# Grouped cross-attention: the lower half of a step's probabilities is made one step later, and the small jobs are dealt anew

## What was changed

In grouped attention VectorE makes the lower half of step n - 1 in step n, after the maximum, the small jobs and the inverse of n; the first step of a group is no longer treated apart, and the low transpose of n - 1 is issued ahead of the high one of n. The values' product begins in step 2u + 4 of unit u, not 2u + 3, and its result is taken a step later, with a drain of 5 steps for 4. Jobs are moved to earlier steps; the values get a third buffer, the turned queries one buffer for two, turned by pairs of heads. The context's four pieces are split from two steps ahead of the group in which their first keys and values are made. In the experts, the scale of the values (a sum, a transpose, a spread, a power) is worked out beside the first blocks and not ahead of them.

```diff
             for n in range(N + DRAIN + 1):          # VectorE
-                first_of_group = n % STEPS == 0
-                if n < N and not first_of_group:
+                if n < N:
                     largest(n)
                 if n:
                     for e in plan[n - 1]:
                         entry(e)
-                if n < N and first_of_group:
-                    largest(n)
                 if n < N:
                     invert(n)
-                    probs_low(n)
+                if 0 <= n - 1 < N:
+                    probs_low(n - 1)
...
             for n in range(N + DRAIN):              # SyncE
+                if 0 <= n - 1 < N:
+                    turn_probs(n - 1, LO, low)
                 if n < N:
                     turn_probs(n, HI, high)
-                    turn_probs(n, LO, low)
...
-        u, half = ((n - 3) // 2, 0) if n % 2 else (n // 2 - 2, 1)
+        u, half = n // 2 - 2, n % 2
         return [("weigh", (half, piece), u) for piece in range(2)] if 0 <= u < UNITS else []
...
             jobs = {
-                0: [("q", 0, to)],
-                1: [("q", 1, to), ("q_eps", 0, to)],
-                2: [("kv", 0, to), ("kv", 1, to)],
-                3: [("kv", 2, to), ("kv", 3, to), ("k_eps", 0, to)],
-                4: [("kv", 4, to), ("kv", 5, to)],
-                5: [("kv", 6, to), ("k_eps", 1, to), ("qT", 0, to), ("qT", 1, to)],
-                6: [("kT", 0, to), ("kT", 1, to)],
-                7: [("kT", 2, to), ("kT", 3, to)]}[s]
+                0: [("qT", 1, g), ("q", 0, to), ("kv", 0, to)],
+                1: [("q", 1, to), ("kv", 1, to), ("q_eps", 0, to)],
+                2: [("kv", 2, to), ("kv", 3, to), ("k_eps", 0, to)],
+                3: [("kv", 4, to), ("kv", 5, to)],
+                4: [("kv", 6, to), ("k_eps", 1, to), ("qT", 0, to)],
+                5: [("kT", 0, to), ("kT", 1, to)],
+                6: [("kT", 2, to), ("kT", 3, to)],
+                7: []}[s]
...
         row, at = divmod(g + 2, G)
         if at == 0 and row < B:
-            if s == 0:
+            if s in (6, 7):
+                jobs = [("enc", s - 6, row)] + jobs
+            if s == 6:
                 jobs = jobs + [("norm", 0, row)]
-            if s == 2:
-                jobs = [("xT", 0, row)] + jobs
+            if s == 7:
+                jobs = jobs + [("xT", 0, row)]
         row, at = divmod(g + 1, G)
-        if at == 0 and row < B and s < 4:
-            jobs = jobs + [("enc", (0, 1, 3, 2)[s], row)]
+        if at == 0 and 0 < row < B and s < 2:
+            jobs = [("enc", (3, 2)[s], row)] + jobs
...
-        qT = [sb(f"qT{i}", [P, 2, HG, S], F32R) for i in range(2)]
+        qT = sb("qT", [P, 2, HG, S], F32R)
-        v = [side.v, sb("v1", [P, 2, KT, DH], F16)]
+        v = [side.v] + [sb(f"v{i}", [P, 2, KT, DH], F16) for i in (1, 2)]
...
-                if n % 2 == 0 and 0 <= n // 2 - 2 < UNITS:      # ScalarE
-                    take_values(n // 2 - 2)
                 if n % 2 and 0 <= (n - 5) // 2 < UNITS:
-                    split_result((n - 5) // 2)
+                    take_values((n - 5) // 2)
+                if n % 2 == 0 and 0 <= n // 2 - 3 < UNITS:
+                    split_result(n // 2 - 3)
...
-                if s == 0:                                      # TensorE, scores
-                    pe.wait_ge(*emptied(("qT", QT - 1, g)))
+                if s in (0, STEPS // 2):
+                    pe.wait_ge(*emptied(("qT", 2 * s // STEPS, g)))
```

More of the change, by code:

```diff
@@ L906, in experts @@
     LAST_PIECE = 5
+    WEIGHTS_SQUARED, LARGEST_OF, SPREAD, BOUND_ROOT, SCALED = 0, 2, 3, 5, 6
     SPLITS_AFTER = 2
@@ L978, in experts @@
         dve_routed = sem("dve_routed")
-        EXPERTS, IN_BLOCK, EXPERT_ROW, TOKENS, ROW_LARGEST, LARGEST, BOUND, OUT_SCALE, KEY_SCALE = range(1, 10)
-        VALUE_W_SQUARED, TOP_EXPED = range(1, 3)
+        EXPERTS, IN_BLOCK, EXPERT_ROW, TOKENS, ROW_LARGEST, KEY_SCALE, LARGEST, BOUND, OUT_SCALE = range(1, 10)
+        TOP_EXPED, VALUE_W_SQUARED = range(1, 3)
         ROOT = 12
@@ L1009, in experts @@
         ps_token = ps_x[:, 0:SLOTS]
-        ps_w = ps_y[:, 0, :]
-        ps_largest = ps_y[0:1, 1, 0:P]
-        ps_spread = ps_g[:, 0, 0:1]
+        ps_w = ps_k[:, 0, :]
+        ps_largest = ps_k[0:1, 1, 0:P]
+        ps_spread = ps_k[:, 1, P:P + 1]
         block = ctx.enter_context(nc.Block())
@@ L1108, in _ @@
                 gather(j)
-            pool.wait_ge(dve_routed, BOUND)
-            nc.gpsimd.tensor_tensor(root[:, :], bound[:, :], half_power[:, 0:1], ALU.pow).then_inc(pool_ready, 1)
             for i in range(NBLK):
@@ L1113, in _ @@
                     gather(i + AHEAD)
+                if i == BOUND_ROOT:
+                    pool.wait_ge(dve_routed, BOUND)
+                    nc.gpsimd.tensor_tensor(root[:, :], bound[:, :], half_power[:, 0:1], ALU.pow).then_inc(pool_ready, 1)
                 if i - 1 in KEYS_SUMMED:
@@ L1137, in beside_high @@
                 if e[0] == "kv":
+                    act.wait_ge(dve_routed, OUT_SCALE)
                     at, top, src = side.kv_view(bank, e[1])
@@ L1146, in _ @@
             keys_values_high(0)
-            act.wait_ge(side.norm_in, 48)
-            nc.scalar.activation(value_w[:, :, :], value_w[:, :, :], ACT.Square).then_inc(act_routed, 1)
             for j in (0, 1, 3):
@@ L1184, in _ @@
                     beside_high(beside[i])
+                if i == WEIGHTS_SQUARED:
+                    act.wait_ge(side.norm_in, 48)
+                    nc.scalar.activation(value_w[:, :, :], value_w[:, :, :], ACT.Square).then_inc(act_routed, 1)
                 if i == LAST_PIECE:
@@ L1259, in _, with largest_values, value_bound, value_scales @@
             nc.vector.tensor_reduce(row_largest[:, :], routing.enc_squares[:, :], AX.X, ALU.max).then_inc(dve_routed, 1)
[L1260 to L1275, removed]
+            def largest_values():
+                dve.wait_ge(pe_routed, LARGEST_TURNED)
+                then(nc.vector.tensor_reduce(w_largest[:, :], ps_w, AX.X, ALU.max))
+                nc.vector.tensor_reduce(largest[:, :], ps_largest, AX.X, ALU.max).then_inc(dve_routed, 1)
+            def value_bound():
+                dve.wait_ge(pe_routed, LARGEST_SPREAD)
+                settled()
+                then(nc.vector.tensor_tensor(bound[:, :], ps_spread, w_largest[:, :], ALU.mult))
+                settled()
+                nc.vector.tensor_scalar(bound[:, :], bound[:, :], 1e-30, None, ALU.max).then_inc(dve_routed, 1)
+            def value_scales():
+                dve.wait_ge(pool_ready, ROOT)
+                then(nc.vector.tensor_scalar(side.v_scale[:, :], root[:, :], VALUE_TOP, None, ALU.mult))
+                settled()
+                then(nc.vector.reciprocal(bound[:, :], side.v_scale[:, :]))
+                settled()
+                nc.vector.tensor_scalar(side.out_scale[:, :], bound[:, :], 1.0 / PROBS_TOP, None, ALU.mult
+                                        ).then_inc(dve_routed, 1)
             def weights_low(j):
@@ L1327, in _ @@
                     weights_low(i + 1)
+                if i == LARGEST_OF:
+                    largest_values()
+                if i == BOUND_ROOT - 1:
+                    value_bound()
+                if i == SCALED:
+                    value_scales()
                 if i in beside:
@@ L1354, in _, with value_weights_summed, largest_spread @@
             mm.then_inc(pe_routed, 1)
[L1355 to L1364, removed]
+            pe.wait_ge(dve_routed, TOKENS)
+            def value_weights_summed():
+                pe.wait_ge(act_routed, VALUE_W_SQUARED)
+                pe.wait_ge(pool_ready, 8)
+                for c in range(DC):
+                    mm = nc.tensor.matmul(ps_w, ones[:, :], value_w[:, c, :], start=c == 0, stop=c == DC - 1)
+                mm.then_inc(pe_routed, 1)
+                pe.wait_ge(dve_routed, ROW_LARGEST)
+                nc.tensor.transpose(ps_largest, row_largest[:, :], eye[:, :]).then_inc(pe_routed, 1)
+            def largest_spread():
+                pe.wait_ge(dve_routed, LARGEST)
+                nc.tensor.matmul(ps_spread, ones[0:1, :], largest[:, :], start=True, stop=True).then_inc(pe_routed, 1)
             def beside_products(e):
@@ L1426, in _ @@
                     mm.then_inc(y_ready, 1)
+                if i == WEIGHTS_SQUARED + 1:
+                    value_weights_summed()
+                if i == SPREAD:
+                    largest_spread()
                 if i in beside:
@@ L1471, in grouped_attention @@
     pieces = [[range(0, 4), range(4, 7)], [range(7, 10), range(10, KT)]]
-    DRAIN = 4
+    DRAIN = 5
     COMBINE = {1: 2, 3: 3, 6: 4, 8: 5, 11: 6, 13: 7}
@@ L1490, in prepared @@
         if to == 1:
-            jobs = {2: [("q", 0, 1)], 3: [("q", 1, 1), ("q_eps", 0, 1)], 5: [("qT", 0, 1), ("qT", 1, 1)]}.get(s, [])
+            jobs = {2: [("q", 0, 1)], 3: [("q", 1, 1), ("q_eps", 0, 1)], 5: [("qT", 0, 1)]}.get(s, [])
         elif to < GROUPS:
```

(42 more changed lines are left out.)

## What the kernel has to compute

```python
def L1_xattn(h, ctx, Wq, Wk, Wv, Wo, qw, kw):        # h: layer norm of x; 16 heads, 4 key heads, 128 wide
    q = rms_norm((h @ Wq).reshape(B, S, 16, 128), qw)
    k = rms_norm((ctx @ Wk).reshape(B, 1601, 4, 128), kw)
    v = (ctx @ Wv).reshape(B, 1601, 4, 128)
    k, v = repeat(k, 4, axis=2), repeat(v, 4, axis=2)
    probs = softmax(einsum("bqhd,bkhd->bhqk", q, k) / 128 ** 0.5)
    return einsum("bhqk,bkhd->bqhd", probs, v).reshape(B, S, 2048) @ Wo

x = x + L0_xattn(layernorm(x), ctx)
x = x + L0_ffn(layernorm(x))            # experts
x = x + L1_xattn(layernorm(x), ctx)     # grouped attention
x = x + L1_ffn(layernorm(x))            # ternary weights, 8-bit activations
```

## Baseline

| what | value |
|---|---|
| median of 3 runs | 1729.36 us |
| the profiled execution's own time | 1723.86 us |
| its span | 1721.9 us |
| TensorE busy (matmul) | 1315.6 us, 76% |
| VectorE busy | 1265.1 us, 73% |
| ScalarE busy | 1004.1 us, 58% |
| GpSimd busy | 557.8 us, 32% |
| first and last exponential of grouped attention begin at | 464.5 and 1620.2 us |

### Profiler output for the unedited kernel

One profiled execution on the slowest core, in us unless ns is written; L12 is line 12 of the kernel. 1 busy time (PEld: TensorE's weight loads), 2 busy tenths in 40 slices (PEclk: granted clock), 3 DMA queues, 4 the chain that ended last, 5 costly groups with the idle time before them and its releaser, 6 DMA issues. The chain is left out here.

```text
span 1721.9 us, 24069 instructions
## 1 busy us (share of the span) xinstructions
PE 1315.6 (76%) x8423; PEld 1151.6 (67%) x8423; DVE 1265.1 (73%) x2252; ACT 1004.1 (58%) x1834; POOL 557.8 (32%) x419
## 2 busy tenths in 40 slices
PE   6898488888468688688878868887886879787645
PEld 5797277777357677577767757776775768676523
DVE  4666688887577877678778767877876787786457
ACT  4674277887355565556655655665665566565335
POOL 2342254432543322423223242322333332131034
PEclk9999599999789998899989889999998999998868
DMA  6141489996187565556566546665674556555510
GB/s 203 63 164 55 146 269 305 294 317 219 44 154 144 106 143 112 110 105 116 110 122 141 105 100 118 112 124 108 135 129 94 110 111 126 106 100 112 111 50 25
DMA packets 499696, 228.99 MB, mean 133 GB/s; under 512 B 441236, under 2 KB 479256, under 8 KB 499192
## 3 DMA queue, kind: packets, MB, share of 16 engines
q1 hardware_dynamic: 495016, 214.99, 54.2%
q0 software_dynamic: 4560, 12.46, 2.8%
HBM read 106.41 MB, written 11.93 MB: 69 GB/s over the span
## 5 line engine op out<-in xcount | busy, mean ns | idle before, releaser
L2066 DVE SCALAR_TENSOR_TENSOR ga_halves<-ga_probs,ga_inv_sum,ga_halves 128x1024 f16<-128x1024 f32 (+1 forms) x256 | 356.5, 1433 | 164.8 <-ACT ga_halves L1906 164.8
L1898 ACT ACTIVATE ga_probs<-ga_ps_s,ga_neg_max 128x1200 f32<-128x1200 f32 (+1 forms) x256 | 235.6, 926 | 368.8 <-DVE ga_neg_max L2051 368.8
L1906 ACT ACTIVATE ga_halves<-ga_probs,ga_inv_sum 128x1024 f16<-128x1024 f32 (+1 forms) x256 | 233.2, 958 | 83.2 <-DVE ga_inv_sum L2059 81.7
L1789 POOL TENSOR_TENSOR ga_oT<-ga_out_n,ga_oT 128x256 fp32r<-128x256 f32 x64 | 59.5, 930 | 499.0 <-ACT ga_oT L1922 499.0
L2093 PE MATMUL ga_ps_t<-side_w_kv,side_encT 128*128 128x256 f32 (+1 forms) x1170 | 165.9, 295 | 71.0 <-POOL side_encT L1755 37.6
L2093 PE MATMUL ga_ps_s<-side_kT,ga_qT 128*128 128x400 f32 (+1 forms) x768 | 176.9, 384 | 45.8 <-DVE side_kT L2026 24.4
L2046 DVE TENSOR_REDUCE ga_part_max<-ga_ps_s 128x1 f32<-128x1200 f32 x128 | 178.9, 1398 | 39.3 <-PE ga_ps_s L2093 39.1
L2093 PEld LDWEIGHTS ga_ps_t<-side_w_kv,side_encT 128*128 128x128 f32 (+1 forms) x1170 | 149.4, 192 | 79.3 <-issue 39.2
L2093 PE MATMUL ga_ps_s<-ga_kT,ga_qT 128*128 128x400 f32 (+1 forms) x768 | 169.2, 371 | 43.0 <-ACT ga_probs L1898 26.2
L2093 PEld LDWEIGHTS ga_ps_s<-side_kT,ga_qT 128*128 128x128 f32 x768 | 155.8, 213 | 53.8 <-DVE side_kT L2026 26.7
L2093 PEld LDWEIGHTS ga_ps_s<-ga_kT,ga_qT 128*128 128x128 f32 x768 | 147.4, 203 | 52.6 <-ACT ga_probs L1898 30.3
(11 more groups left out here) (294 smaller groups left out, 2509.3 us busy)
## 6 DMA issues: line engine op xcount, KB each, us to landing
ex_raw<-in_L_ffn_packed SPq DMA_DIRECT2D x63, 704.0 KB
side_w_q_raw<-in_L_xattn_Wq SPq DMA_DIRECT2D x16, 512.0 KB
side_w_q_raw<-in_L_xattn_Wo SPq DMA_DIRECT2D x16, 512.0 KB, 4.5
mix_y_rows<-ex_y SPq DMA_DIRECT2D x63, 128.0 KB
side_enc<-in_ctx_turned SPq DMA_DIRECT2D x12, 512.0 KB, 4.9
ca_keys<-in_ctx_turned SPq DMA_DIRECT2D x12, 464.0 KB, 5.9
ca_cache<-in_ctx SPq DMA_DIRECT2D x4, 1024.0 KB, 7.0
ga_pT<-ga_halves SPq DMA_TRANSPOSE x256
```

The costliest lines, as they stand in the source:

```text
L1789: nc.gpsimd.tensor_tensor(oT[:, h, LO, :], out_n[:, :], f32(oT[:, h, HI, :]), ALU.subtract).then_inc(out_lo, 1)
L1898: nc.scalar.activation(dst, src, ACT.Exp, bias=neg_max[:, n % 2:n % 2 + 1], accum_out=half_sum[:, n % 4, k:k + 1]).then_inc(exped, 1)
L1906: nc.scalar.activation(halves[n % 2][:, HI, a:z], probs[n % PB][:, a:z], ACT.Copy, scale=inv_sum[:, n % 2:n % 2 + 1]).then_inc(high, 1)
L2066: nc.vector.scalar_tensor_tensor(halves[n % 2][:, LO, a:z], probs[n % PB][:, a:z], inv_sum[:, n % 2:n % 2 + 1], halves[n % 2][:, HI, a:z], ...
```

## On the chip

New time over old: 0.8782, so faster.

The changed kernel takes 1518.6 us (median of 3 runs, 1516.65 to 1521.84), against 1729.36 us before: a ratio of 0.8782, 95% interval 0.8758 to 0.8807.

A forecast was written before the change was run, and what follows sets the result against it. A loop through VectorE and ScalarE, not one full engine, bounds grouped attention; 9.18 us a step falls to 8.0, 150 us over 127 steps. 1729 - 150 + 6 - 4 gives about 1581 us, between 1540 and 1640.

The forecast's parts named there:

- The loop and the main cause: In grouped attention, a VectorE-ScalarE loop sets the step; filling VectorE's wait for ScalarE's upper half saves 1.30 us a step.
- its old price: In grouped attention, the lower half stays on VectorE's path at 2 x 1.48 us a step.
- a TensorE that would be 94% busy: In grouped attention, TensorE needs 7.26 us a step, 94% busy at 7.7 us; 0.3 us a step added for that.
- The waits for scores: VectorE's score waits in grouped attention, 0.38 us a step; earlier context pieces and jobs take perhaps half, 0.2 us.
- the strongest way to a slower kernel: Grouped attention's lower-half transposes land too late, ScalarE waits every step: some 9.3 us a step, 1750 us; slower: 0.04.
- The longer drain behind the last step: At the end of grouped attention, the later drain costs part of a step, some 6 us.
- the shorter head of the experts: Moving the value scale out of the head of the experts, where TensorE is busy, returns about 4 us.

## Looking back

### Why the prediction was wrong

- **The loop and the main cause were right.** A step of grouped attention (128 queries of one head against all keys; its probabilities are kept as a rounded upper half and a lower half that holds the rest) was bound by a chain through VectorE and ScalarE: maximum, exponentials, inverse, upper half, lower half. VectorE stood idle in it for ScalarE's first piece of the upper half, 164.8 us in 128 waits. Making the lower half of the step before in that place removes the whole wait. This delay alone, with the old deal of jobs, took the kernel from 1727.94 to 1563.7 us: 164 us of a gain of about 210. That is the main cause. That this gain equals the wait is partly chance: the lower halves also gave 32 us, and longer waits for scores, exponentials and turned keys took back 41.
- **The step that failed: the lower half was to stay on VectorE's path at its old price, two pieces of 1.48 us a step.** It stays there, but not at that length. The price was read as the cost of the work. A step's two pieces took 2.79 us in the kernel before (356.5 us in 128 steps), and 0.77 of that was lost in meetings with GpSimd: pairs that met no arithmetic of GpSimd took 2.02 us. In the changed kernel a pair takes 2.34 us, and VectorE has 57.6 us less to do in the 128 of them. That this reaches the end one for one was shown both ways. A single wait in the kernel before, which keeps GpSimd's subtraction for the output off the lower half, cut the lower halves by 29.2 us and the time by 28.6 (1699.37 us). The subtraction put back beside the lower half in the changed kernel, with a second output buffer, added 26.7 us to the lower halves and 23.6 us to the time (1542.18 us). About half of the 57.6 us comes with the delay (32 us in the run with the delay alone, where the output's subtraction moves by a step too), and half with the new deal of jobs (29 us in the run without the delay, where the split of the query weights hardly meets the lower half any more); together they are about additive. The Trainium skill, page SBUF — State Buffer, section Who interferes with whom, says that a VectorE instruction with two inputs in SBUF contends with a GpSimd instruction that reads SBUF. The trace agrees: the lower half reads probabilities and upper half from SBUF, and a pair of them took 2.02 us alone and 2.51 in a meeting. Not every meeting costs, though: 13 larger pieces in the changed kernel ran beside nothing of GpSimd but a power of 128x8 or 128x5 values, for 16.7 us in all, and kept their 1.28 us. The maximum reads PSUM. Its larger part stayed at a mean of 1398 to 1402 ns in every run, and in the changed kernel it took 1.40 us both in the 80 steps in which arithmetic of GpSimd ran beside it and in the 48 in which none did.
- **The other step that failed: 0.3 us a step were added for a TensorE that would be 94% busy.** It was 88% busy (839.7 of 950.1 us), at 7.48 us a step, and its fullness cost nothing that shows. With a third of the product with the values left out, TensorE was busy for 55 us less and the kernel took 1520.32 us, against 1518.6 with the whole product. The 7.26 us a step that were read as its need (7.15 over the whole stage) belonged to the slower kernel: its granted clock there was 0.92 of full speed on average, with 248 us of the stage idle, and 0.98 in the changed kernel, with 110 us idle, where the same work took 6.6 us a step.
- **The waits for scores were to fall by 0.2 us a step and fell by 0.1** (38.7 to 25.5 us), as the sum of two opposite effects, of which the forecast had one. With the new deal of jobs alone they fell to 1.3 us, more than was forecast; with the delay alone they rose to 64.8, as VectorE then asks for scores earlier. What the forecast did not have either is 22 us for the squares of the keys, which come with the new deal (22.9 us without the delay), and 17 us more for the exponentials.
- **What was named as the strongest way to a slower kernel, DMA transposes of the lower half that land too late for ScalarE, is real and small.** ScalarE waited 27.7 us in 24 steps for them, at most 2.0 us; VectorE never did.
- **The longer drain behind the last step (+6 us) and the shorter head of the experts (-4 us) did not show.** From the last exponential to the end of the span it was 101.7 us before and 100.0 after; over all kernels, 98.4 and 101.7 us with the old drain and 94.8 to 101.8 with the new one. Grouped attention began at 464.5 to 468.7 us in three kernels with the old head and at 464.1 to 469.8 in five with the new one. Terms of this size are lost in that scatter.
- **The sum again, in measured terms,** over the 127 steps: 163.5 us of wait removed, 68.6 us less busy time (59.6 of it in the lower halves, where one pair has moved out of the stretch), 13.2 less for scores, 17.4 more for exponentials, 22 for squares: 206 us, against 205.6 measured. The forecast had 165 for the wait and 25 for the scores, and took off 38 for TensorE. In each step it was 0.45 us short for the lower half and 0.3 us too careful for TensorE, and the new waits for exponentials and squares gave back 0.3 of this.

What is open: how much each of the moved jobs brings by itself, as the new deal, the third value buffer, the single buffer of turned queries and the new head of the experts were only run together; and, in the delay, how much of the 32 us comes from moving the lower half and how much from moving the output's subtraction.

### What to carry to other kernels

A mean duration on the engine that bounds the loop is not yet the cost of its work: compare the instructions that ran beside nothing with those that met GpSimd, shape by shape, and put elementwise work on SBUF operands of the two engines at different times, beside instructions that read PSUM if there are any. Where one engine waits in every step for another's first piece, work of the step before is the thing to put into the gap, if the buffers allow it. A busy time of TensorE read at a granted clock of 0.92 is no floor: here 7.15 us a step became 6.61 for the same work at 0.98.

### What was not expected of the hardware

A piece of the lower half and a GpSimd subtraction that meet do not share: the one that began later is drawn out. With the subtraction put back beside the lower half and two output buffers, in one meeting the larger of a step's two pieces (1.28 us alone) began 0.16 us ahead of the subtraction and kept its length; the subtraction (0.72 us alone) took 1.72, and the smaller piece (0.82 us alone), which began before the subtraction had ended, took 1.31. From the timeline of that run, VectorE's and GpSimd's lines:

```profile
1021.57 1.28 DVE L2096 SCALAR_TENSOR_TENSOR ga_halves<-ga_probs,ga_inv_sum,ga_halves 128x1024 f16<-128x1024 f32 x1
...
1021.73 1.72 POOL L1815 TENSOR_TENSOR ga_oT<-ga_out_n,ga_oT 128x256 fp32r<-128x256 f32 x1 [7.35 <-DVE ga_inv_sum L2089]
...
1022.77 1.31 DVE L2096 SCALAR_TENSOR_TENSOR ga_halves<-ga_probs,ga_inv_sum,ga_halves 128x577 f16<-128x577 f32 x1
```

In the kernel before, too, 61 larger pieces that met only the subtraction kept 1.28 us, and 49 smaller ones that met only it took 1.29 us on average. A weight split of 2.39 us on GpSimd that began 0.25 us ahead of a pair of lower halves made them 3.95 us long, as if they had stood still until it ended. From the timeline of the kernel before:

```profile
1110.34 2.39 POOL L1744 TENSOR_TENSOR ga_w_in<-side_w_q_raw,ga_w_in 128x1024 fp32r<-128x1024 f32 x1
1110.59 3.95 DVE L2066 SCALAR_TENSOR_TENSOR ga_halves<-ga_probs,ga_inv_sum,ga_halves 128x1024 f16<-128x1024 f32 x2 [1.29 <-ACT ga_halves L1906]
```

2.39 - 0.25 + 2.02 is 4.16 us, close to the 3.95. The wait view shows nothing of it: an instruction that stands still behind the other engine counts as busy. And TensorE's average granted clock in grouped attention rose from 0.92 to 0.98 with the same work in less time, so part of its busy time before was the slower clock.
